# Edge groups gathered once into a ring of eight places, in both walks of a graph kernel

### What does this kernel compute?

```python
# first graph layer, node = layernorm(x)
msg = node[src] * edge_attr[:, None]
deg = jnp.clip(segment_sum(ones_like(edge_attr), dst, N), 1.0)
agg = segment_sum(msg, dst, N) / deg[:, None]
...
# second graph layer, h = (x @ W).reshape(N, 4, 64)
e = leaky_relu(a_src[src] + a_dst[dst], 0.2)
m = segment_max(e, dst, N)
p = exp(e - m[dst])
denom = segment_sum(p, dst, N)
out = segment_sum((p / (denom[dst] + 1e-16))[:, :, None] * h[src], dst, N)
```

### Which lines change?

The tables of sources and weights are now by group, not by step, so the 391 groups are each gathered once (782 indirect DMAs in a walk in place of 880), four groups to a chunk, into a ring of eight places. A step finds its group's place, and the number of groups that must have landed, in a new table `step_rows` in SBUF, by register loads (`value_load`); SyncE counts the groups that are done with (`freed`) for POOL, by one register load a group.

In the first walk ScalarE multiplies the gathered rows by the edge weights in place, a column of ones stands beside the rows so that one product of 257 columns gives both sum and count, and VectorE's weighing of the one-hot matrix and the separate count are gone. In the second walk the weighed rows and exponents go to a ring of their own with four places (`WRING`). The diff is cut to its core; the rest makes, stores and loads the tables.

```diff
-U = 5
+U = 4
 RING = 2 * U
 SPARE = NT
 HOT = RING // 2
+WRING = 4
...
+            outs = [group_src, step_dst, group_weight]
...
+            r = Order(dve, row_own)
+            r.mark(dve.tensor_copy(step_rows[:, 0, :], tile_row[0][:, :]))
+            r.mark(dve.tensor_scalar(step_rows[:, 2, :], tile_row[1][:, :], 1.0, None, ALU.add))
+            r.link(dve.tensor_copy(step_group[:, :], tile_row[1][:, :]))
+            dve.tensor_scalar(step_rows[:, 1, :], step_group[:, :], RING - 1, None, ALU.bitwise_and
+                              ).then_inc(tables_ready, 1)
...
+    def tile_of(self, eng, s):
+        return eng.value_load(self.rows[0:1, 0, ds(s, 1)], min_val=0, max_val=SPARE)
+    def place_of(self, eng, s):
+        return eng.value_load(self.rows[0:1, 1, ds(s, 1)], min_val=0, max_val=RING - 1)
+    def groups_needed(self, eng, s):
+        return eng.value_load(self.rows[0:1, 2, ds(s, 1)], min_val=1, max_val=NG)
+    def steps_until_done(self, eng, g):
+        return eng.value_load(self.group_end[0:1, ds(g, 1)], min_val=1, max_val=STEPS)
+def in_turns(eng, period, head, first, last, tail, body):
+    assert (last - first) % period == 0
+    for j in range(head, first):
+        body(j, j % period)
+    with eng.Fori(first, last, period) as j:
+        for k in range(period):
+            body(j + k, (first + k) % period)
+    for j in range(last, tail):
+        body(j, j % period)
+def each_group(eng, body):
+    in_turns(eng, RING, 0, RING, NG - NG % RING - RING, NG, body)
+def gather_rows(pool, tables, source, rows, width, rows_in, picked, picked_ready, gathers_begun, freed):
     src_of = tables.src[:, :, :].rearrange("p s g -> p (s g)")
-    chunks = STEPS // U
+    chunks = -(-NG // U)
...
+            if isinstance(t, int) and t * U + u >= NG:
+                continue
             if not first and u % 2 == 0:
-                pool.wait_ge(product_ready, t * U + min(u + 2, U) - RING)
+                pool.wait_ge(freed, t * U + min(u + 2, U) - RING)
                 pool.sem_inc(gathers_begun, 1)
             for g in range(GE):
                 pool.indirect_dma_start(
-                    rows[:, half * U + u, g, :], None, source,
+                    rows[:, half * U + u, g, 0:width], None, source,
                     bass.IndirectOffsetOnAxis(picked[:, at, u * GE + g:u * GE + g + 1].bitcast(U32), 0)
                 ).then_inc(rows_in[half * U + u], 16)
     pool.wait_ge(tables.loaded, tables.count)
     pick(0, 0)
-    for t in range(chunks % 4 + 4):
-        gather(t % 4, t)
-    with pool.Fori(chunks % 4 + 4, chunks, 4) as t:
-        for n in range(4):
-            gather((chunks + n) % 4, t + n)
+    in_turns(pool, 4, 0, 4, chunks - chunks % 4 - 4, chunks, gather)
     pool.wait_ge(picked_ready, chunks + 1)
+def landed_by(g, u):
+    return (g - u) * (16 * GE // RING) + 16 * GE
...
-        rows = st.sbuf("rows", [P, RING, GE, D])
+        rows = st.sbuf("rows", [P, RING, GE, D + 1])
         picked = st.sbuf("picked", [P, 4, U * GE], I32)
         hot = st.sbuf("hot", [P, HOT, GE, P])
-        weighted = st.sbuf("weighted", [P, HOT, GE, P])
-        part = [st.psum(f"part{i}", [P, D]) for i in range(2)]
-        count = [st.psum(f"count{i}", [P, 1]) for i in range(2)]
+        part = [st.psum(f"part{i}", [P, D + 1]) for i in range(2)]
...
+            sp.wait_ge(tables.loaded, tables.count)
+            def free(g, u):
+                done = tables.steps_until_done(sp, g)
+                sp.wait_ge(product_ready, done)
+                sp.sem_inc(freed, 1)
+            each_group(sp, free)
         @block.gpsimd
         def _(pool):
-            gather_rows(pool, tables, a.normed_dram.ap(), rows, rows_in, picked, picked_ready, gathers_begun,
-                        product_ready)
+            gather_rows(pool, tables, a.normed_dram.ap(), rows, D, rows_in, picked, picked_ready, gathers_begun,
+                        freed)
+        @block.scalar
+        def _(act):
+            def weigh(g, u):
+                act.wait_ge(rows_in[u], landed_by(g, u))
+                for i in range(GE):
+                    x = rows[:, u, i, 0:D]
+                    last = act.activation(x, x, ACT.Copy, scale=tables.weight[:, ds(g, 1), i])
+                last.then_inc(weighted, 1)
+            act.wait_ge(tables.loaded, tables.count)
+            each_group(act, weigh)
         @block.vector
         def _(dve):
+            dve.memset(rows[:, :, :, D:D + 1], 1.0).then_inc(ones_set, 1)
             dve.wait_ge(tables.loaded, tables.count)
             def one_hot(s, u):
-                at = u % HOT
                 d = tables.dst[:, ds(s, 1), :].rearrange("p o g -> p (o g)")
-                w = tables.weight[:, ds(s, 1), :].rearrange("p o g -> p (o g)")
-                dve.tensor_tensor(hot[:, at, :, :], a.columns[:, None, :].to_broadcast([P, GE, P]),
+                dve.tensor_tensor(hot[:, u % HOT, :, :], a.columns[:, None, :].to_broadcast([P, GE, P]),
                                   d[:, :, None].to_broadcast([P, GE, P]), ALU.is_equal).then_inc(hot_ready, 1)
-                dve.wait_ge(hot_ready, s + 1)
-                dve.tensor_tensor(weighted[:, at, :, :], hot[:, at, :, :],
-                                  w[:, :, None].to_broadcast([P, GE, P]), ALU.mult).then_inc(weighted_ready, 1)
             def add(s, u):
-                j = dve.value_load(tables.tile[0:1, ds(s, 1)], min_val=0, max_val=SPARE)
+                j = tables.tile_of(dve, s)
                 dve.wait_ge(product_ready, s + 1)
-                dve.wait_ge(sums_added, 2 * s)
-                total = a.sums[:, ds(j, 1), 0:D].rearrange("p o d -> p (o d)")
-                degree = a.sums[:, ds(j, 1), D:D + 1].rearrange("p o d -> p (o d)")
+                after(dve, sums_added, s)
+                total = a.sums[:, ds(j, 1), 0:D + 1].rearrange("p o d -> p (o d)")
                 dve.tensor_tensor(total, total, part[u % 2][:, :], ALU.add).then_inc(sums_added, 1)
-                dve.tensor_tensor(degree, degree, count[u % 2][:, :], ALU.add).then_inc(sums_added, 1)
             def steps(t, first):
                 for u in range(RING):
...
             def steps(t, first):
                 for u in range(RING):
                     s = t * RING + u
-                    pe.wait_ge(weighted_ready, s + 1)
-                    pe.wait_ge(rows_in[u], t * (16 * GE) + 16 * GE)
-                    if not (first and u < 2):
-                        pe.wait_ge(sums_added, 2 * s - 2)
+                    place = tables.place_of(pe, s)
+                    needed = tables.groups_needed(pe, s)
+                    pe.wait_ge(hot_ready, s + 1)
+                    pe.wait_ge(weighted, needed)
+                    after(pe, sums_added, s - 1)
                     for g in range(GE):
-                        pe.matmul(count[u % 2][:, :], hot[:, u % HOT, g, :], a.ones_col[:, :],
-                                  start=(g == 0), stop=(g == GE - 1))
-                    for g in range(GE):
-                        last_mm = pe.matmul(part[u % 2][:, :], weighted[:, u % HOT, g, :], rows[:, u, g, :],
+                        last_mm = pe.matmul(part[u % 2][:, :], hot[:, u % HOT, g, :],
+                                            rows[:, ds(place, 1), g, :].rearrange("p o d -> p (o d)"),
                                             start=(g == 0), stop=(g == GE - 1))
                     last_mm.then_inc(product_ready, 1)
+            pe.wait_ge(ones_set, 1)
...
+        weighted = st.sbuf("weighted", [P, WRING, GE, W1H])
...
+            sp.wait_ge(tables.loaded, tables.count)
+            def pass_on(g, u):
+                sp.wait_ge(rows_in[u], landed_by(g, u))
+                sp.sem_inc(landed, 1)
+                if not isinstance(g, int) or g >= RING // 2:
+                    done = tables.steps_until_done(sp, g - RING // 2)
+                    sp.wait_ge(rows_weighted, done)
+                    sp.sem_inc(freed, 1)
+            each_group(sp, pass_on)
         @block.gpsimd
         def _(pool):
-            gather_rows(pool, tables, a.projected_dram.ap(), rows, rows_in, picked, picked_ready, gathers_begun,
-                        product_ready)
+            gather_rows(pool, tables, a.projected_dram.ap(), rows, W1H, rows_in, picked, picked_ready, gathers_begun,
+                        freed)
         @block.scalar
         def _(act):
...
             def exponent(s, u, ring):
                 act.wait_ge(z_ready, s + 1)
-                act.activation(rows[:, u, :, D:W1H], z[:, u % 2, :, :], ACT.Exp).then_inc(p_ready, 1)
+                after(act, product_ready, s + 1 - WRING)
+                act.activation(weighted[:, u % WRING, :, D:W1H], z[:, u % 2, :, :], ACT.Exp).then_inc(p_ready, 1)
...
             def add_source(s, u, ring):
                 dve.wait_ge(parts_summed, s + 1)
-                landed(dve, u, ring)
```

(116 more changed lines are left out.)

13 lines of the change are left out of this document (4 added, 9 removed).

### What does the profiler show before the change?

The page is one execution under the profiler, slowest core; times in us unless marked ns, Lnnn a source line. Parts: engine busy times, 40 slices in busy tenths (PEclk is TensorE's granted clock), DMA queues, the critical chain, the costliest instruction groups (busy, mean ns, idle before and its releaser), DMA issues. The chain is left out here.

```text
span 4644.3 us, 73412 instructions
## 1 busy us (share of the span) xinstructions
PE 3407.2 (73%) x16189; PEld 2736.0 (59%) x16190; DVE 2939.7 (63%) x9296; ACT 1073.4 (23%) x2410; POOL 2822.8 (61%) x2884
## 2 busy tenths in 40 slices
PE   3988888888699965599277731887888788836683
PEld 2766666666577754599166631555555555525583
DVE  5444444444488877455669963666666666677455
ACT  0000000000255533366132210222222222212462
POOL 4777777777444435433037765777777777717342
PEclk8666666666799986799699975667767776655896
DMA  5333333333200013332420001333333333313446
GB/s 182 102 103 102 103 101 103 102 102 103 83 13 14 15 26 106 105 96 91 132 58 3 3 16 37 97 96 97 97 97 97 96 98 96 98 43 115 122 125 207
DMA packets 241037, 404.07 MB, mean 87 GB/s; under 512 B 69697, under 2 KB 168517, under 8 KB 240714
## 3 DMA queue, kind: packets, MB, share of 16 engines
q0 software_dynamic: 115104, 289.59, 21.7%
q1 hardware_dynamic: 115258, 111.85, 8.1%
q10 hardware_dynamic: 10608, 1.88, 0.3%
HBM read 321.53 MB, written 81.07 MB: 87 GB/s over the span
## 5 line engine op out<-in xcount | busy, mean ns | idle before, releaser
L379 POOL DMA_INDIRECT att_rows<-projected,att_picked x880 | 902.0, 1025 | 256.1 <-issue 235.8
L379 POOL DMA_INDIRECT agg_rows<-normed,agg_picked x880 | 853.1, 969 | 256.1 <-issue 235.8
L476 PE MATMUL agg_part<-agg_rows,agg_weighted 128*128 128x256 f32 x1760 | 748.5, 569 | 0.0
L2261 PE MATMUL att_part<-att_rows,att_hot 128*128 128x260 f32 x1760 | 734.3, 560 | 0.3 <-DVE att_rows L2212 0.3
L473 PEld LDWEIGHTS agg_count<-ones_col,agg_hot 128*128 128x128 f32 x1760 | 354.6, 271 | 325.1 <-issue 202.5
L444 DVE TENSOR_TENSOR sums<-sums,agg_part 128x256 f32 x440 | 185.4, 421 | 515.9 <-PE agg_part L476 491.8
L476 PEld LDWEIGHTS agg_part<-agg_rows,agg_weighted 128*128 128x128 f32 x1760 | 454.9, 285 | 60.4
L2261 PEld LDWEIGHTS att_part<-att_rows,att_hot 128*128 128x128 f32 x1760 | 434.3, 273 | 64.3 <-DVE att_rows L2212 1.2
L473 PE MATMUL agg_count<-ones_col,agg_hot 128*128 128x1 f32 x1760 | 343.4, 299 | 165.2 <-DMA agg_rows<-normed,agg_picked 138.6
L2244 PEld LDWEIGHTS att_ps_logit<-att_table,att_hot_turned 128*128 128x128 f32 x880 | 182.9, 258 | 459.1 <-issue 458.9
L1414 POOL DMA_INDIRECT results<-mix_experts_result,mix_experts_result_id x220 | 213.4, 970 | 374.3 <-DVE mix_experts_result L1506 340.5
(11 more groups left out here) (359 smaller groups left out, 7255.8 us busy)
## 6 DMA issues: line engine op xcount, KB each, us to landing
mix_experts_rows<-slots SPq DMA_DIRECT2D x110, 258.0 KB
mix_sum_got<-results SPq DMA_DIRECT2D x28, 896.0 KB
agg_rows<-normed,agg_picked POOLq DMA_INDIRECT x880, 2.7
att_rows<-projected,att_picked POOLq DMA_INDIRECT x880, 2.8
projected<-attention_sums SPq DMA_DIRECT2D x7, 910.0 KB
nodes<-x SPq DMA_DIRECT2D x7, 896.0 KB, 11.7
normed<-nodes SPq DMA_DIRECT2D x7, 896.0 KB, 5.6
conv_x_in<-x SPq DMA_DIRECT2D x49, 128.0 KB, 2.0
```

The source lines that it names most:

```text
L379: pool.indirect_dma_start(rows[:, half * U + u, g, :], None, source, bass.IndirectOffsetOnAxis(picked[:, at, u * GE + g:u * GE + g + 1].bi ...
L476: last_mm = pe.matmul(part[u % 2][:, :], weighted[:, u % HOT, g, :], rows[:, u, g, :], start=(g == 0), stop=(g == GE - 1))
L2261: mm = pe.matmul(part[u % 2][:, :], hot[:, u, g, :].bitcast(F32), rows[:, u, g, :], start=(g == 0), stop=(g == GE - 1))
```

### What were the times without the change?

| What | Value |
|---|---|
| median of the runs | 4648.47 us |
| profiled execution, its own time | 4646.07 us |
| span of its trace | 4644.3 us |
| PE, DVE, ACT, POOL busy over the span | 3407.2, 2939.7, 1073.4, 2822.8 us |
| 80 to 1217 us (first walk): PE, DVE, ACT, POOL busy | 984.08, 554.38, 0.00, 872.79 us |
| 2870 to 4084 us (second walk): PE, DVE, ACT, POOL busy | 979.91, 787.33, 260.66, 951.60 us |
| granted TensorE clock in the first and second walk | 0.67, 0.70 of full speed |

### What did the forecast say?

Both walks were taken as bound by POOL's gather queue, with VectorE's register loads bounding the changed second walk. First walk 85 us gained, second 38 us lost: 4648 - 85 + 38 = 4600 us, between 4400 and 4750.

### Did it help?

Run time went up by 5.9%.

The changed kernel takes 4919.4 us (median of four runs, 4918.06 to 4924.16) against 4647.9 us of the kernel before, measured beside it: a ratio of 1.0587, 95% interval 1.0568 to 1.0605, so 5.9% slower. The profiled execution has a span of 4918.7 us.

What follows compares the result with a forecast made beforehand.

Steps and rivals of the forecast that it cites:

- faster as the likelier sign: Whole kernel: chance 0.58 of faster by over 0.2%, 0.08 of within 0.2%, 0.34 of slower by over 0.2%.
- The 40 us: First walk: given back from 126 us for TensorE's two partly hidden register loads a step, leaving 85 us gained.
- 0.55 us for all else: Second walk, VectorE's step: 0.3 us for short operations and 0.25 us waiting for the addition, beside four loads.
- the 0.3 us: Second walk: VectorE's sequencer handing over the short operations from the weighing on, before three loads.
- My price: One register load, priced from VectorE's weighing in the first walk: 0.55 to 0.65 us if loads do not overlap.
- 0.25 us: Second walk: VectorE's wait for the addition of the logits, before the one load ahead of the weighing.
- the way to the slow side: Second walk: loads of 0.65 us make 3.15 us a step, 180 us more; kernel 4740 us; no separate chance.
- the case of overlapping loads: Both walks: if consecutive loads overlap, both savings stand, kernel about 4400 us; no separate chance.
- The planning stage: Stage outside the two walks: claimed to change by a few microseconds.
- The rivals: Second walk, named with the experiments: ring of eight, SyncE freeing, ring of four or TensorE's clock sets it; no chance given.

### Why was the prediction wrong?

I forecast 4600 us, between 4400 and 4750, and faster as the likelier sign. It was 4919.4 us, slower by 5.9%.

**The main cause.** VectorE's sequencer became the bound of the second walk. It carries the register loads, with their bounds checks, that find a group's place and the number of groups to wait for. With three such loads a step added to the old kernel, and nothing else, it took 4893.1 us in place of 4647 us. With the two loads of the place taken out of the changed kernel, and a fixed tile read instead, it took 4398.6 us in place of 4919.4 us; with those two loads put back and their values unused, 4827.5 us.

**The first walk: right in kind, too timid.** I took the gathers as its bound, 98 fewer of them as 126 us, and gave back 40 us for TensorE's two register loads a step. It gained 135 us (1137 to 1002 us): gathers started every 1.271 us where it was 1.283 us. TensorE lost its count products, was busy 691 of 1002 us, and the loads hid in its idle time. The 40 us were a term that didn't show.

**The second walk: the right mechanism, sized far too small.** I forecast 1245 us for 440 steps, 38 us more than before; it grew by 408 us. A step was to be four loads of 0.57 us and 0.55 us for all else, 2.83 us; a regular step of the changed kernel took 3.56 us, and 3.67 us on the mean, with the longer steps at the turns of the loop. What failed is the size of these terms.

From the weighing of the rows to the next addition of the source logits I had 0.3 us for handing over short operations and three loads: 2.01 us. With the place loaded but a fixed tile read it was 2.43 us, and 1.72 us with one of the three loads fewer (the load ahead of the weighing was left out there too). So the third load in a row took 0.71 us, where I had 0.57. With 0.71 us for each the 0.3 us comes out right, 0.3 + 2 x 0.71 = 1.72; the first two loads were not measured apart, so that a dearer rest is not ruled out. My price came from one gap: 0.50 us idle behind an operation of 0.43 us, 0.93 us from start to start, into which 0.71 us fits as well. The three loads miss 0.42 us.

From the addition to the weighing I had 0.25 us and one load, 0.82 us, and it was 0.90 us. Here two errors nearly cancel, which was luck: without the load it was 0.64 us, as the sum and the bend stand in between, and the load added only 0.26 us. Addressing two operands by a loaded register, which I had at nothing, added 0.23 us, and the longer steps at each turn of the loop 0.11 us on the mean. Together that is 0.84 us a step and 370 us in 440 steps, all that the second walk took beyond my forecast.

**The sign.** I did name the way to the slow side, at 4740 us, with loads of 0.65 us. It had the right cause and was still 180 us too low: 228 us too little for the second walk, less the 50 us more that the first walk gained. A load in a row took more than 0.65 us too, and the addressing and the turns of the loop stand in neither sum. The low end of my range, 4400 us, was the case of overlapping loads. Loads in a row do not overlap here: in the changed kernel three of them left VectorE idle for 1.35 us, against 0.53 us for two and 1.20 us for three with a fixed tile read instead.

**What held.** The gathers were the bound of both walks before (VectorE stood idle 401.2 us for their landings in the second), and 98 fewer are worth nearly what was computed: once VectorE had two loads fewer, the second walk took 1084.0 us from its first gather to its last in place of 1206.5, 122.5 us less where I had 134. VectorE was not out of the way even then: two loads a step gave it 2.49 us a step of its own, against 2.47 us of gathers. The planning stage cost nothing to be seen.

**The rivals.** The smaller ring, its freeing through SyncE and the ring of four weighed places were all in the run that took 4398.6 us, so they were not the cause. POOL then waited 54.7 us for SyncE to free a place, where it had waited 5.5 us for a place before the change: the new freeing and the smaller ring held up the gathers no longer than this, and part of it may be VectorE's pace. POOL's 619 us of waiting for SyncE in the changed kernel passed VectorE's delay on. The granted clock of 0.50 in the second walk is a consequence: it also fell to 0.50 when only loads were added to the old kernel, and stood at 0.78 where two of the four loads were gone. VectorE, which set the pace, waited for no product of TensorE from 3000 to 4000 us of the changed kernel.

**Of what the load's cost consists.** The bounds checks seem to make the larger part. Without six of the eight checks of a step the kernel took 4635.9 us, 283 us less and 0.26% under the kernel before, with all four loads; three of the loads were written by another call there, whose own price was not tested. One load instruction fewer, with values and checks kept, gave 82 us. The Trainium skill, in "DMA: Bandwidth & Descriptors", section "Latency and other measured facts", puts the floor of a `tensor_load` at about 600 ns. The runs agree in size for a load with its checks: the third one in a row added 0.71 us to the way from weighing to addition. What a single unchecked load costs was not measured by itself.

### What carries over to other kernels?

A register load is work for the sequencer of the engine that does it, and no busy time shows it. Before adding one, write down that engine's whole turn, every handed-over operation and every wait on its own result among it, and compare it with what bounds the step; idle time of an engine that is put down to a DMA can hold one load and not four (it was 401.2 us in 440 steps here, 0.91 us a step). Then ask for each load whether its bounds must be checked at run time, whether one load can bring two values, and whether an engine with little to do can make the wait.

### What was unexpected of the hardware?

- A bounds check behind a register load cost about 0.11 us on VectorE, if the call without checks loads at the same price: six of them, 0.65 us a step and 283 us of the kernel.
- Two checked loads whose values no instruction used cost 429 us (4398.6 to 4827.5 us).
- Two values fetched by one load instruction saved only 0.19 us a step against two loads.
- TensorE was granted half its clock, 1.2 GHz, for the whole second walk when a step grew from 2.74 us (granted 0.70) to 3.67 us; its products were the same. At 3.30 us a step it was 0.50 too, and at 2.49 us the mean was 0.78. With most checks off, at 3.02 us a step, it was at 0.50 as well, and TensorE was then busy 92% of the time (973.6 of 1060 us), close to being the next bound: ScalarE waited 177.9 us in 1000 us for its product.
